# Attention outputs and softmax denominators from one product per head, normalised through 32x32 transposes on VectorE

## The diff under test

A head's values now stand in 17 columns: 16 of V and a column of ones. One product per head writes 32 rows, of which the first 16 are the outputs, the 17th the denominator, and the others unused columns of the next head. Even and odd heads go to separate columns of the banks. VectorE takes both banks out with a 32x32 block transpose, which puts queries on partitions, inverts the denominators (20 columns), multiplies, and transposes back into `aT`. The next batch's products wait for the first transpose (`d_tk`). `take_v` copies with one instruction, the zeroed strips of V are gone, and ones are written in their place. SyncE stores the last low part of K before it loads any side of the stacks, and loads Q and K sides of the first pair before the second pair's. Values of the last five batches (four before) lie outside the expert weights' memory, and expert 1 is loaded ahead of expert 0.

```diff
@@ -176,11 +175,12 @@
         rstd = sb("rstd", [P, NT])
         nmr = sb("nmr", [P, NT])
         xn = sb("xn", [P, 2, D])
-        PW = 3 * HD
-        VW = H // 2 * PW
-        LATE = 4
+        PW = HD + 1
+        VW = H * PW
+        OW = 2 * HD
+        LATE = 5
         RB = (B + 1) // 2
-        EXPERTS = (2, 3, 4, 5, 6, 0, 1, 7)
+        EXPERTS = (2, 3, 4, 5, 6, 1, 0, 7)
 
 
         Qs = arena[:, 0:SQ].bitcast(fp16)
...
@@ -199,15 +199,24 @@
         pe_all = arena[:, SQ + SK:SQ + SK + H * T].rearrange("p (h q) -> p h q", h=H)
         HQ = H // 4
         w16 = arena[:, SQ + SK:SQ + SK + 6 * D].bitcast(fp16).rearrange("p (s w k d) -> p s w k d", s=2, w=3, k=KD)
+        NV = 2
         xnR = arena[:, SQ + SK + 6 * D:SQ + SK + 6 * D + KD * B * TL].bitcast(fp16).rearrange("p (a n) -> p a n", a=2 * KD)
-        NV = 2
-        Vm_flat = sb("Vm", [P, LATE * VW])
+        Vm_flat = sb("Vm", [P, LATE * VW + HD])
         Vr_flat = sb("Vr", [P, 2 * VW])
-        Vl = sb("Vl", [P, NV, H // 2, PW])
-        v_groups = [t.rearrange("p (b h w) -> p b h w", h=H // 2, w=PW) for t in (weights[:, 0:(B - LATE) * VW], Vm_flat[:, :], Vr_flat[:, :])]
+        Vl = sb("Vl", [P, NV, VW + HD])
+
+        def by_head(t):
+            return t.rearrange("p (b h w) -> p b h w", h=H, w=PW)
+
+        v_groups = [by_head(t) for t in (weights[:, 0:(B - LATE) * VW], Vm_flat[:, 0:LATE * VW], Vr_flat[:, :])]
 
         def values_of(b):
             return v_groups[0][:, b] if b < B - LATE else v_groups[1][:, b - (B - LATE)]
+
+        def value_cols(b, hd):
+
+            flat, o = (weights, VW * b) if b < B - LATE else (Vm_flat, VW * (b - (B - LATE)))
+            return flat[:, o + PW * hd:o + PW * hd + OW]
 
         def rests_of(g):
             return v_groups[2][0:TL * min(RB, B - RB * g), g]
...
@@ -218,8 +227,13 @@
         pl_words = sb("pl", [P, 2 * H * TL])
         pk = pl_words[:, 0:H * TL].rearrange("p (h q) -> p h q", h=H)
         shift = sb("shift", [P, 1])
-        attended = sb("attended", [P, 2 * D])
-        rd = attended[:, 0:2 * T].rearrange("p (r q) -> p r q", r=2)
+        QB = (T + 31) // 32
+        attended = sb("attended", [P, 2 * 2 * QB * OW])
+        by_query = attended[:, :].rearrange("p (r q b w) -> p r q b w", r=2, q=2, w=OW)
+        xn_flat = xn[:, :, :].rearrange("p z d -> p (z d)")
+        shares = xn_flat[:, 0:2 * QB * OW].rearrange("p (r b w) -> p r b w", r=2, w=OW)
+        tail_q = xn_flat[:, 2 * QB * OW:2 * (QB + 1) * OW].rearrange("p (r w) -> p r w", r=2)
+        rd = xn_flat[:, 2 * (QB + 1) * OW:2 * (QB + 1) * OW + 4 * QB].rearrange("p (r q b) -> p r q b", r=2, q=2)
         aT = shared_c[:, :].rearrange("p (k n) -> p k n", k=KD)
 
 
...
@@ -362,9 +376,10 @@
 
         block = ctx.enter_context(nc.Block())
 
-        def accumulated(r, j):
-
-            return ps[32 * j:32 * j + 32, 512 * (6 + r):512 * (7 + r)]
+        def accumulated(r, q, j):
+
+            o = 512 * (6 + r) + 32 * QB * q
+            return ps[32 * j:32 * j + 32, o:o + T]
 
         NQ = len(QC)
 
...
@@ -421,16 +436,14 @@
             def load_values(b):
                 z = b % NV
                 o = TL * (b % RB)
-                sp.dma_start(Vl[0:TL, z, :, :].rearrange("p h w -> p (h w)"),
+                sp.dma_start(Vl[0:TL, z, 0:VW],
                              rests_of(b // RB)[o:o + TL].rearrange("p h w -> p (h w)")).then_inc(s_v[z], 16)
 
             for w in range(4):
-                if w == 3:
-                    sp.wait_ge(s_qkout[0], 16 * 4)
-                    load_side(0, 0)
                 sp.wait_ge(d_lo, NQ * (w + 1))
                 sp.dma_start(qk_rows(w, 1), qk[:, w, 1, :]).then_inc(s_qkout[w // 2], 16)
-            load_side(1, 0)
+            sp.wait_ge(s_qkout[0], 16 * 4)
+            load_side(0, 0)
 
             def load_mrow(b):
                 sp.wait_ge(d_mT, b + 1)
...
@@ -441,10 +454,11 @@
 
             sp.wait_ge(s_qkout[1], 16 * 4)
             load_side(0, 1)
+            load_side(1, 0)
             load_side(1, 1)
             load_mrow(0)
             sp.wait_ge(a_v, 2)
-            sp.wait_ge(d_vz, 1)
+            sp.wait_ge(d_vz, 3)
             load_values(0)
             load_values(1)
             load_side(2, 0)
...
@@ -726,10 +738,7 @@
                 act.wait_ge(p_v, n + 1)
                 dst = rests_of(n) if n < 2 else values_of(n - 2)
                 m = dst.shape[0]
-                for q in range(2):
-                    last = nc.scalar.copy(dst[:, :, 2 * HD * q:2 * HD * q + HD],
-                                          bank(6 + n % 2, D)[0:m, :].rearrange("p (h w) -> p h w", w=2 * HD)[:, :, HD * q:HD * (q + 1)])
-                last.then_inc(a_v, 1)
+                nc.scalar.copy(dst[:, :, 0:HD], bank(6 + n % 2, D)[0:m, :].rearrange("p (h w) -> p h w", w=HD)).then_inc(a_v, 1)
 
             act.wait_ge(c_const, 1)
             for u in range(4 * NQ):
...
@@ -998,9 +1007,10 @@
                 V.scalar_tensor_tensor(out=qk_cols(qk[:, w, 1, :], u), in0=qk_bank(u), scalar=bqk[:, w:w + 1],
                                        in1=qk_cols(qk[:, w, 0, :], u), op0=ALU.add, op1=ALU.subtract).then_inc(d_lo, 1)
                 if u < 3:
-                    zeroed = V.memset(v_groups[u][:, :, :, HD:2 * HD], 0.0)
-                    if u == 2:
-                        zeroed.then_inc(d_vz, 1)
+                    V.memset(v_groups[u][:, :, :, HD:PW], 1.0).then_inc(d_vz, 1)
+                    if u < 2:
+                        flat, o = ((weights, (B - LATE) * VW), (Vm_flat, LATE * VW))[u]
+                        V.memset(flat[:, o:o + HD], 0.0)
                 if u == 3:
                     dve.wait_ge(p_bv, 1)
                     dve.wait_ge(s_par, 16 * NPAR)
...
@@ -1036,15 +1046,22 @@
 
             both = ps[:, 3072:4096].rearrange("p (r c) -> p r c", r=2)
 
-            def invert_sums(b):
+            def take_outputs(b):
                 dve.wait_ge(p_pv, b + 1)
-                V.reciprocal(rd, both[:, :, T:2 * T]).then_inc(d_rc, 1)
+                V.transpose(attended[:, :].rearrange("p (r n) -> p r n", r=2), both[:, :, 0:2 * QB * 32]).then_inc(d_tk, 1)
 
             def normalise(b):
-                dve.wait_ge(d_rc, b + 1)
-                V.tensor_tensor(tile_order(aT, b, 0), both[:, :, 0:T - LAST].rearrange("p r (a c) -> p r a c", c=8),
-                                rd[:, :, 0:T - LAST].rearrange("p r (a c) -> p r a c", c=8), ALU.mult)
-                V.tensor_tensor(tile_order(aT, b, 1), both[:, :, T - LAST:T], rd[:, :, T - LAST:T], ALU.mult).then_inc(d_at, 1)
+                dve.wait_ge(d_tk, b + 1)
+                link(V.reciprocal(rd, by_query[:, :, :, :, HD]))
+                for r in range(2):
+                    last = V.tensor_tensor(shares[:, r].rearrange("p b (q d) -> p q b d", q=2), by_query[:, r, :, :, 0:HD],
+                                           rd[:, r].unsqueeze(3).to_broadcast([P, 2, QB, HD]), ALU.mult)
+                link(last)
+                link(V.transpose(tail_q, shares[:, :, QB - 1]))
+                for r in range(2):
+                    V.transpose(tile_order(aT, b, 0)[:, r, 0:16], shares[:, r, 0:QB - 1])
+                V.tensor_copy(tile_order(aT, b, 0)[:, :, 16], tail_q[:, :, 0:8])
+                V.tensor_copy(tile_order(aT, b, 1), tail_q[:, :, 8:8 + LAST]).then_inc(d_at, 1)
 
             dve.wait_ge(c_const, 1)
             for part in range(3):
...
@@ -1058,14 +1075,14 @@
                 if b + 1 < B:
                     keep_maxrows(b + 1)
                 if b:
-                    invert_sums(b - 1)
+                    take_outputs(b - 1)
                 if b + 2 < B:
                     maxima(b + 2, 1)
                 if b:
                     normalise(b - 1)
                 if b + 2 < B:
                     maxima(b + 2, 2)
-            invert_sums(B - 1)
+            take_outputs(B - 1)
             normalise(B - 1)
 
 
...
@@ -1438,25 +1455,22 @@
                 z = b % NV
                 if q == 0:
                     if b:
-                        pe.wait_ge(d_at, b)
+                        pe.wait_ge(d_tk, b)
                     pe.wait_ge(s_v[z], 16 * (b // NV + 1))
                 pe.wait_ge(a_ex, 5 * b + (3, 5)[q])
 
-                def product(r, c, n, values, weights):
+                for r in range(2):
                     for j in range(HQ):
                         hd = HALF * r + 2 * j + q
-                        last = mm(accumulated(r, j)[:, c:c + n], values(hd), weights[:, hd, 0:n],
-                                  start=(q == 0 and c == 0), stop=(q == 1 and c == T + P), tile_position=(0, 32 * j))
-                    return last
-
+                        mm(accumulated(r, q, j), value_cols(b, hd), pe_all[:, hd, :], start=(q == 0), stop=False, tile_position=(0, 32 * j))
                 for r in range(2):
-                    product(r, 0, T, lambda hd: values_of(b)[:, hd // 2, HD * q:HD * (q + 2)], pe_all)
```

(18 more changed lines are left out.)

## What the kernel has to compute

```
h = concatenate([tok(x), txt], axis=1)              # 16 batches, T = 141 tokens, 256 columns
y = layernorm(h)                                    # attention: 16 heads of 16 columns
att = softmax(where(causal, q @ k.T / sqrt(16), -inf))   # per batch and head, 141 x 141
h = h + (att @ v) @ wp + bp
gating = softmax(layernorm(h) @ Wg + bg)            # best 2 of 8 experts, hidden 512
h = h + (sum of the 2 gated experts' outputs) @ Wf + bf
```

## Baseline

| what | value |
|---|---|
| time, median of three runs | 577.22 us (571.51 to 578.24) |
| profiled execution: time, span | 578.43 us, 576.7 us |
| busy: TensorE, VectorE, ScalarE, GpSimd | 491.4, 366.4, 283.7, 269.8 us |
| chain that ended last: PE, DVE, DMA, issue | 61%, 18%, 10%, 5% of the span |
| chain: output products (L1448), reciprocal (L1041) | 8%, 3% of the span |
| last store of low parts of Q and K | queued at 96.05 us, landed at 108.00 us |
| attention: first scores, last reciprocal | 112.99 us, 259.63 us |

### One profiled run, no edit

The page is one execution under the profiler, slowest core; times in us unless marked ns, Lnnn a source line. Parts: engine busy times, 40 slices in busy tenths (PEclk is TensorE's granted clock), DMA queues, the critical chain, the costliest instruction groups (busy, mean ns, idle before and its releaser), DMA issues.

```text
span 576.7 us, 16164 instructions
## 1 busy us (share of the span) xinstructions
PE 491.4 (85%) x6242; PEld 332.9 (58%) x6242; DVE 366.4 (64%) x795; ACT 283.7 (49%) x530; POOL 269.8 (47%) x303
## 2 busy tenths in 40 slices
PE   8975699488889798877961789999999999999867
PEld 7863356236566566666861446666666666665455
DVE  2879662066778677717778756666666666666145
ACT  4555456215645655651260046666656655665253
POOL 9300260007557656650060288888866666563100
PEclk9996699787988989968865699999999999999989
DMA  7900145527567764230031065655555655553384
GB/s 235 248 1 1 68 156 199 112 54 156 130 143 172 159 149 108 63 95 1 0 110 55 18 230 192 199 195 192 192 204 195 212 203 186 200 190 128 113 273 116
DMA packets 44356, 81.53 MB, mean 141 GB/s; under 512 B 6128, under 2 KB 30592, under 8 KB 44288
## 3 DMA queue, kind: packets, MB, share of 16 engines
q0 software_dynamic: 14288, 52.31, 28.1%
q1 hardware_dynamic: 28880, 25.52, 16.6%
q10 hardware_dynamic: 1120, 2.71, 1.4%
HBM read 65.13 MB, written 14.93 MB: 139 GB/s over the span
## 4 chain that ended last, share of the span: by engine, by line
PE 61%; DVE 18%; DMA 10%; issue 5%; ACT 4%; SPq 1%; POOL 1%; POOLq 0%; ACTq 0%; DVEq 0%
PE ps L1562 19%; PE ps L1582 10%; PE ps L1448 8%; DMA qk_scratch<-weights 4%; DVE attended L1041 3%; PE ps L1572 3%; PE ps L1492 3%; DVE mx L1014 3%; PE ps L1338 2%; PE ps L1626 2%; PE ps L1284 2%; PE ps L1352 2%; PE ps L1554 2%; PE ps L1371 1%; DMA stage<-in_L_ffn_W 1%
## 5 line engine op out<-in xcount | busy, mean ns | idle before, releaser
L1562 PE MATMUL ps<-weights,shared_c 128*128 x516 | 125.2, 379 | 0.8 <-ACT shared_c L807 0.8
L756 ACT ACTIVATE arena<-ps,shift 128x512 f32<-128x512 f32 x64 | 40.3, 679 | 69.3 <-PE ps L1352 69.3
L1562 PEld LDWEIGHTS ps<-weights,shared_c 128*128 128x128 f16 x516 | 47.0, 98 | 41.7 <-issue 1.2
L812 ACT COPY arena<-ps 128x1024 f16<-128x1024 f16 x43 | 43.5, 1012 | 51.2 <-PE ps L1572 51.2
L1582 PE MATMUL ps<-weights,arena 128*128 x516 | 64.5, 274 | 2.4 <-ACT arena L812 2.4
L1014 DVE TENSOR_REDUCE mx<-ps 128x8 f32<-128x1024 f32 x32 | 38.3, 1198 | 41.5 <-PE ps L1352 41.5
L607 POOL DMA_INDIRECT y_scratch<-shared_c,dst_i x43 | 42.9, 998 | 40.3 <-DVE shared_c L1191 35.3
L1582 PEld LDWEIGHTS ps<-weights,arena 128*128 128x128 f16 x516 | 46.4, 97 | 25.2 <-issue 19.0
L580 POOL DMA_INDIRECT shared_c<-x_scratch,src_i x43 | 41.1, 955 | 37.0 <-DVE tab L1174 24.5
L573 POOL TENSOR_TENSOR weights<-stage,weights 128x512 f16<-128x512 f32 x24 | 27.9, 1160 | 60.5 <-ACT weights L749 60.2
L592 POOL DMA_INDIRECT arena<-in_b,tab x43 | 47.8, 1111 | 13.1 <-issue 13.1
(11 more groups left out here) (226 smaller groups left out, 1038.3 us busy)
## 6 DMA issues: line engine op xcount, KB each, us to landing
stage<-in_L_ffn_W POOLq DMA_DIRECT2D x24, 256.0 KB, 3.3
weights<-in_L_ffn_W POOLq DMA_DIRECT2D x24, 256.0 KB, 3.7
arena<-qk_scratch SPq DMA_DIRECT2D x32, 141.0 KB, 4.1
weights<-in_patches SPq DMA_DIRECT2D x8, 384.0 KB, 10.3
x_scratch<-shared_c SPq DMA_DIRECT2D x3, 768.0 KB, 3.7
qk_scratch<-weights ACTq DMA_DIRECT2D x4, 564.0 KB
qk_scratch<-weights SPq DMA_DIRECT2D x4, 564.0 KB
arena<-qk_scratch SPq DMA_DIRECT2D x32, 70.5 KB, 4.2
```

What stands on the lines that cost most here:

```text
L756: nc.scalar.activation(pe_all[:, HALF * r + q:HALF * (r + 1):2, 0:P], bank(2 + r).rearrange("p (j k) -> p j k", j=HQ), ACT.Exp, bias=shift ...
L812: nc.scalar.copy(sT[:, t.z, :, :, :].rearrange("p s m n -> p (s m n)"), bank(2).bitcast(fp16)).then_inc(a_sT, 1)
L1562: last = mm(o, xt[:, z, x, k, :], wres[:, s, bass.ds(e, 1), c:c + HID].rearrange("p e n -> p (e n)"), start=(k + x + s == 0), stop=(k == K ...
```

## A guess before measuring

VectorE was to bound each attention batch at 6.5 us of work, the batch falling to about 7.0 us. 577 - 8 (loop) - 4 (start) - 2 (last batch) = 563, with low-clock gains 561 us, range 551 to 570.

## Measured

Slower: a run takes 2.2% more time than it did.

The changed kernel takes 587.93 us, median of four runs (587.25 to 590.0), against 576.66 us before (571.51 to 578.24): 1.0222 times the time before, 95% interval 1.018 to 1.0263, some 11 us slower.

What follows compares the result with a forecast made beforehand.

Steps and rivals of the forecast that it cites:

- The halved products: Attention loop, TensorE: 32 of a batch's 64 products go, 1.4 us less a batch; the loop gives some 8 us.
- VectorE needs 6.5 us a batch: Attention loop: VectorE needs 6.5 us a batch as before and becomes the bound; the batch falls only to about 7.0 us.
- The new operations: VectorE, attention loop: transposes, small reciprocal, multiplies and copies, 2.45 us a batch in place of 2.5.
- the old rest: VectorE, attention loop: maxima and the remaining unchanged work, 4.0 us a batch.
- The clock: Stretches at a lower clock or with issue gaps gain somewhat more from fewer products: 561 us instead of 563.
- A batch takes 7.57 us before: Attention loop before the change: reciprocals of batches 1 and 12 start 83.24 us apart, taken as 7.57 us a batch.
- The earlier store of the last low parts of Q and K: Start of attention: the store, queued behind loads at 96.05 us, is sent at once and brings 4 us.
- The last batch gains 2 us: End of attention: the last batch's products (4.78 us) halve, longer normalising takes 0.5 back, leaving 2 us.
- The way to slower that was named: Attention loop: ten short VectorE operations with waits take 4 us, not 2.5; batch 8 us, end 580; chance of slower 0.04.

## Review

### Why the prediction was wrong

The kernel was forecast at 561 us (551 to 570) and took 587.93. **The main cause is that GpSimd's subtraction, which splits the expert weights in high and low parts and reads SBUF, holds VectorE's short operations in nearly every batch of the changed kernel: they don't finish before it does.** With the subtraction replaced by two memsets of the same length the changed kernel took 567.78 us instead of 587.93; with one memset in its place the kernel before took 575.39 us, no different from itself (0.9988, interval 0.9942 to 1.0033). In the changed kernel a multiply of 16 columns by a mask took 1513 ns on average, 175 without the subtraction, and each time ended 0.03 or 0.04 us after it.

The account in three runs, all with the changed kernel's VectorE operations: with two memsets in place of the subtraction and every output product issued a second time into columns that nothing reads, so the old number of products, 576.06 us, which is the time before; with each product issued once 567.78, so 8.3 us are gained; with GpSimd's subtraction back 587.93, so 20 us are lost. That leaves the measured loss of 11. The 20 us are not all waiting beside the subtraction. At the same granted clock of 0.50 a batch took 9.5 us with the subtraction and 8.6 with one memset, 11 us in twelve batches. The rest goes with the clock: with two memsets it was 0.86 between 160 and 205 us, and two batches at 1.00 took 6.8 us each. These prices are from one trace each.

Step by step:

- *The halved products are worth 1.4 us a batch in TensorE's work, of which some 8 us remain in the loop.* Right in size, in part by luck, as the 8 us were reckoned from a batch of 7.57 us that was a miscount (below). The kernel before without its denominator products took 566.42 us where it took 573.95 on that chip (7.5 us), and the first two of the three runs above differ by 8.3.
- *VectorE needs 6.5 us a batch, as before, and a batch falls to 7.0 us.* This is the step that failed. The new operations were put at 2.45 us and the old rest at 4.0. Measured, the new ones take 847 + 270 + 2 x 322 + 246 + 2 x 290 + 388 + 160 ns = 3.1 us, and the multiply by the mask, counted with the old rest at its undisturbed time, takes 1.3 us more than that (1513 ns for 175). VectorE was at work for 7.7 us of each 9.5 (36.65 of 45 us between 160 and 205). Nor was its work the whole batch: in the turn from 181.17 us VectorE's part of the chain took 5.8 us, and then TensorE's took 3.7, in series and at the lower clock, where the prediction let the longer of two overlapping engines decide. The forecast size was within reach: with two memsets, two batches at full clock took 6.8 us each. The sum took VectorE's times from a kernel in which the two engines seldom met, and asked only whether GpSimd's splitting was long enough to be a bound, not what it does to VectorE while it runs. The kernel before already had the warning: of the sixteen multiplies by the mask eleven took under 0.2 us and one took 1.50 us, ending at 184.03 beside a subtraction that ended at 183.98:

```profile
182.53 1.50 DVE L1022 TENSOR_TENSOR mx<-mxl,jmask 128x16 f32<-128x16 f32 x1
...
182.81 1.17 POOL L573 TENSOR_TENSOR weights<-weights 128x512 f16<-128x512 f32 x1
```

- *Why nearly every batch.* With TensorE's products short, VectorE became the main part of the chain that sets the batch, and ScalarE's casts, GpSimd's subtractions and VectorE's maxima fell into a fixed order in which they meet each turn: twelve multiplies by the mask in a row, from 137.50 us on, took 1.28 us or more. Moving the normalising behind the last maxima (588.37 us) or replacing the held multiply by reductions (587.70 us) only moved the hold to other operations. The mechanism by which the order locks was read from the traces and not tested by itself.
- *The clock.* The prediction expected that stretches at a lower clock would gain from fewer products. Instead the granted clock fell from 0.89 to 0.56 between 160 and 205 us. That looked like the cause and was tested as such: with the products issued twice it rose to 0.78 and the kernel took 589.85 us, as the second products cost time too. Without the subtraction and with no product twice one trace had 0.86 (two memsets) and another 0.62 (one memset, median 567.12 us). So the low clock alone doesn't make the kernel slower than before: at 0.50 and with the multiply not held a batch took 8.6 us, against 8.36 before. But it takes much of the gain: 8.6 us is some 1.8 us more than batches took at 1.00. Whether the hold brings the clock down was not tested by itself, and what decides between the levels when the multiply is not held was left open.
- *A batch takes 7.57 us before.* A miscount: the two reciprocals named are those of batches 1 and 11, ten batches apart, which makes 8.32 us. The loop had more to give than was thought; with two memsets a batch took 7.60 us.
- *The earlier store of the last low parts of Q and K brings 4 us at the start.* The store went 3.17 us earlier but took 13.67 us to land instead of 11.95, with loads queued 0.6 us behind it; the first scores came 1.3 us earlier.
- *The last batch gains 2 us.* Right: from its first output product to the output projection it took 7.40 us before (254.76 to 262.16) and 5.62 after (266.20 to 271.82).
- *The way to slower that was named*, short operations with waits between them that take 4 us, gave 580 us. They are nine and took 3.1 us, and with the subtraction gone and the old number of products the kernel took 576.06 us, as before. So this was not the way it went.

The Trainium skill bears on the hold: its page "SBUF — State Buffer", section "SBUF: two separate sides", says that VectorE and GpSimd share a port pair as "an exclusive lock, not a bandwidth split", taken by a VectorE operation in a mode that uses two ports or with two SBUF inputs, the latter only against a GpSimd operation that reads SBUF. The traces agree: the multiply with two SBUF inputs took 1513 ns beside the subtraction and 174 ns beside the memset, and reductions with one input (151 ns) were not held. The page also says that whichever starts first gets the pair; by the recorded starts this case differs, as the multiply starts at 185.06 us, the subtraction at 185.33, and it is the multiply that waits. On the clock, the Trainium skill's page "TensorE: Matmul & The Clock Gate", section "Part 1: The HAM clock gate", says that the throttled state is the default and that activity releases it; the run with the products issued twice, in which it rose from 0.56 to 0.78, agrees.

### What to carry to other kernels

When a change gives VectorE many short operations, look at what GpSimd does in the same microseconds: find an operation of a few columns in the groups whose mean is several times its undisturbed time, and see in the timeline whether it ends with a GpSimd operation. Moving or reshaping the held operation moved the hold here. For the multiply with two inputs in SBUF what counted was whether GpSimd read SBUF at that time; a plain copy was held beside a memset too. And when the clock falls with the change, ask first which engine TensorE waits for: filling TensorE with unread products raised the clock from 0.56 to 0.78 and brought no time.

### What the runs showed of the hardware that was not expected

A VectorE multiply of 16 columns that takes 0.17 us alone took 1.28 to 1.48 us beside one GpSimd subtraction of 128x512 (1.16 us), the longer ones when it started during the transfer issue before the subtraction (start 185.06 us, subtraction from 185.33). Beside two subtractions in a row (241.76 to 244.03 us) one took 2.58 us. A plain copy with one SBUF input was held too, and by a memset as well, which the two-input multiply was not:

```profile
194.80 0.53 POOL L587 MEMSET weights<- 128x512 f16 x1
...
195.01 0.34 DVE L1064 COPY shared_c<-xn 128x16 f32<-128x16 f32 x1
```

The copy starts at 195.01 us and ends at 195.35, 0.02 us after the memset (194.80 + 0.53 = 195.33); undisturbed it took 0.13 us. VectorE's 32x32 block transpose of 128x640 fp32 from PSUM took 847 ns, not far from the 765 that the reductions' rate gives (1224 ns for 1024 columns). Those of 128x128 from SBUF took 290 ns, nearly twice what that rate gives (153).
